# Selective scan in a decoder kernel: two of four chunks of delta u times B go through a spread and a multiply, and a pass's output projection moves behind the next pass's first products

**Profile.** The page is one execution under the profiler, slowest core; times in us unless marked ns, Lnnn a source line. Parts: engine busy times, 40 slices in busy tenths (PEclk is TensorE's granted clock), DMA queues, the critical chain, the costliest instruction groups (busy, mean ns, idle before and its releaser), DMA issues. The chain is left out here.

```text
span 6672.9 us, 80698 instructions
## 1 busy us (share of the span) xinstructions
PE 5776.5 (87%) x32178; PEld 3272.7 (49%) x32178; DVE 3816.1 (57%) x6598; ACT 2841.5 (43%) x4539; POOL 1748.4 (26%) x1876
## 2 busy tenths in 40 slices
PE   7978999998778899989998879995958979799776
PEld 4434444445344575756666563324833444333344
DVE  5656777774654365656565127772247754678512
ACT  5543444441044264646464215662124545366400
POOL 2302333331131062625354002202032222221012
PEclk9989999997889899999999869997979989799888
DMA  1000000000000000000000000002520000000032
GB/s 48 1 3 1 1 1 1 1 1 20 10 18 7 26 1 1 1 1 1 1 1 1 10 39 1 1 1 85 190 72 1 1 16 1 29 1 1 33 103 83
DMA packets 47926, 135.33 MB, mean 20 GB/s; under 512 B 4822, under 2 KB 31990, under 8 KB 41534
## 3 DMA queue, kind: packets, MB, share of 16 engines
q1 hardware_dynamic: 38094, 77.67, 3.4%
q0 software_dynamic: 9456, 52.50, 2.2%
HBM read 99.42 MB, written 31.20 MB: 20 GB/s over the span
## 5 line engine op out<-in xcount | busy, mean ns | idle before, releaser
L73 PE MATMUL PS<-SC 128*128 128x128 f32 (+13 forms) x16624 | 2982.3, 410 | 142.4 <-ACT SC L79 69.4
L79 ACT ACTIVATE SC<-PS 128x1024 f32<-128x1024 f32 (+8 forms) x2581 | 1943.3, 779 | 2241.2 <-PE PS L73 1878.7
L73 PEld LDWEIGHTS PS<-SC 128*128 128x128 f32 (+6 forms) x16624 | 1431.7, 138 | 1473.1 <-issue 604.3
L94 DVE TENSOR_REDUCE SC<-PS 128x1 f32<-128x512 f32 (+5 forms) x2368 | 1516.4, 681 | 615.3 <-PE PS L73 603.1
L82 POOL TENSOR_TENSOR SC<-SC 128x1024 f32<-128x1024 f32 (+3 forms) x892 | 1189.1, 1343 | 1701.9 <-ACT SC L79 1386.6
L73 PE MATMUL PS<-AR 128*128 128x512 f32 (+8 forms) x4286 | 1223.0, 401 | 67.3 <-DVE SC L82 15.2
L76 PE MATMUL PS<-AR,SC 128*104 128x128 bf16 (+3 forms) x4692 | 546.8, 263 | 514.3 <-DVE SC L85 216.2
L73 PEld LDWEIGHTS PS<-AR 128*128 128x128 f32 (+4 forms) x4286 | 661.9, 179 | 508.4 <-issue 318.8
L73 PE MATMUL PS<-SC,AR 128*128 128x512 f32 (+8 forms) x1968 | 777.3, 521 | 38.3 <-DVE SC L82 20.5
L91 DVE TENSOR_TENSOR_SCAN SC<-SC,PS 128x512 f32<-128x512 f32 x512 | 611.0, 1237 | 318.9 <-PE PS L73 284.5
L76 PEld LDWEIGHTS PS<-AR,SC 128*104 128x104 bf16 (+3 forms) x4692 | 426.1, 139 | 728.6 <-issue 406.4
(11 more groups left out here) (72 smaller groups left out, 1817.1 us busy)
## 6 DMA issues: line engine op xcount, KB each, us to landing
xg<-AR SPq DMA_DIRECT2D x20, 512.0 KB, 5.3
SC<-in_pk11e SPq DMA_DIRECT2D x8, 1152.0 KB, 6.5
SC<-in_pk11e SPq DMA_DIRECT2D x8, 1028.0 KB, 5.1
SC<-xg SPq DMA_DIRECT2D x23, 256.0 KB, 3.0
yg<-SC SPq DMA_DIRECT2D x23, 256.0 KB, 2.2
SC<-xg SPq DMA_DIRECT2D x8, 512.0 KB, 6.1
yg<-SC SPq DMA_DIRECT2D x8, 512.0 KB, 3.3
AR<-in_pk SPq DMA_DIRECT2D x2, 1562.0 KB, 8.5
```

The source lines that it names most:

```text
L73: return Step(self.real and self.real.matmul(*a, **k))
L79: return Step(self.real and self.real.activation(*a, **k))
L94: return Step(self.real and self.real.tensor_reduce(*a, **k))
```

**Old kernel.**

- median of 3 runs: 6674.91 us (6674.24 to 6683.78)
- the profiled execution: 6674.7 us, span 6672.9 us
- mean granted TensorE clock: 0.914 of full speed
- TensorE, matmul: 5776.5 us busy, 87% of the span
- VectorE: 3816.1 us, 57%
- ScalarE: 2841.5 us, 43%
- GpSimd: 1748.4 us, 26%

**Computes.**

```python
def _mamba(x, in_proj_w, conv_w, conv_b, x_proj_w, dt_proj_w, dt_proj_b, A_log, D, out_proj_w):
    xz = x @ in_proj_w
    xc, z = jnp.split(xz, 2, axis=-1)
    ...
    xc = jax.nn.silu(xc)
    dbl = xc @ x_proj_w
    dt = dbl[..., :DT_RANK]
    Bm = dbl[..., DT_RANK:DT_RANK + D_STATE]
    Cm = dbl[..., DT_RANK + D_STATE:]
    delta = jax.nn.softplus(dt @ dt_proj_w + dt_proj_b)
    A = -jnp.exp(A_log)
    def step(h, t):
        d_t, B_t, C_t, u_t = t
        h = h * jnp.exp(d_t[..., None] * A) + (d_t * u_t)[..., None] * B_t[:, None, :]
        return (h, jnp.einsum('bdn,bn->bd', h, C_t))
    ...
    y = ys.transpose(1, 0, 2) + xc * D
    y = y * jax.nn.silu(z)
    return y @ out_proj_w
```

**Patch.** In a step, chunks 0 and 2 keep their diagonal product. For chunks 1 and 3, TensorE spreads B to all partitions with one bf16 matmul of 96 rows and 512 columns, as it does for C, and VectorE multiplies the bank by delta u in place (`dve_dB`, a new tensor_tensor that reads and writes PSUM) before the scan. VectorE's order in a step becomes: multiply 1, scan 0, scan 1, multiply 3, scan 2, scan 3. Only chunks 0 and 2 are turned at a pass's start: half the transposes, and 256 columns in place of 512 to copy out. At a pass's end all eight tiles of the output projection come after `pe_delta` of the next pass, and VectorE takes all of them out; the last pass is as it was.

```diff
     def pe_delta(self, e, sq):
                 if c == 0 and sq > 0:
-                    e.wait_ge(K.av, ("6 out", sq - 1, 2 + half))
+                    e.wait_ge(K.av, ("6 z", sq - 1, 1, half))
...
-        if sq > 2:
-            e.wait_ge(K.vv, ("6 turned", sq - 1, 2))
...
     def pe_turn(self, e, sq):
-            for c in range(4):
-                t = e.transpose(K.PS[:, (tb + 4) % 8, 128 * c:128 * c + 128], self.du[:, c, 128 * tb:128 * tb + 128], K.ident)
+            for c in (0, 2):
+                t = e.transpose(K.PS[:, (tb + 4) % 8, 64 * c:64 * c + 128], self.du[:, c, 128 * tb:128 * tb + 128], K.ident)
...
     def pe_dB(self, e, sq, k, g):
         for c in (2 * g, 2 * g + 1):
             x = 4 * k + c
+            bank = 4 + x % 3
             if x >= 3:
                 e.wait_ge(K.vv, ("6 h", sq, *divmod(x - 3, 4)))
-            for j in range(4):
-                t = e.matmul(K.PS[:, 4 + x % 3, 128 * j:128 * j + 128], self.duT[:, 4 * half + j, 128 * c:128 * c + 128],
-                             self.Dg[k % 2][:, 128 * j:128 * j + 128], start=True, stop=True)
+            if c % 2 == 0:
+                for j in range(4):
+                    t = e.matmul(K.PS[:, bank, 128 * j:128 * j + 128], self.duT[:, 4 * half + j, 64 * c:64 * c + 128],
+                                 self.Dg[k % 2][:, 128 * j:128 * j + 128], start=True, stop=True)
+            else:
+                t = e.matmul(K.PS[:, bank, :], bc(self.eye3[0:96, n:n + 1], [96, 128]), self.bcs[0:96, self.half(half)], start=True, stop=True)
             t.then_inc(K.mm, ("6 dB", sq, k, c))
...
     def pe_out(self, e, sq, tiles, on):
         e.wait_ge(K.av, ("6 z", sq, 1, 3))
+        if sq < 3:
+            e.wait_ge(K.av, ("6 BT", sq + 1))
         for i in tiles:
             e.wait_ge(K.vv, ("6 gated", sq, i // 4, 3))
-            if i == 4 and tiles[0] == 4:
+            if i >= 2:
+                e.wait_ge(on, ("6 out", sq, i - 2))
+            elif sq < 3:
                 e.wait_ge(K.vv, ("6 bcs", sq + 1, 1))
                 e.wait_ge(K.av, ("6 dbl", sq + 1, 1))
-            elif i >= tiles[0] + 2:
-                e.wait_ge(on, ("6 out", sq, i - 2))
...
     def pe(self, e):
                 self.pe_before(e, sq + 1)
-                self.pe_out(e, sq, range(0, 4), K.av)
                 self.pe_delta(e, sq + 1)
-                self.pe_out(e, sq, range(4, 8), K.vv)
+                self.pe_out(e, sq, range(8), K.vv)
...
     def act_turned(self, e, sq, half):
-            e.activation(self.duT[:, tb, :], K.PS[:, (tb + 4) % 8, :], ACT.Copy).then_inc(K.av, ("6 duT", sq, tb))
+            e.activation(self.duT[:, tb, 0:256], K.PS[:, (tb + 4) % 8, 0:256], ACT.Copy).then_inc(K.av, ("6 duT", sq, tb))
...
     def act_spread(self, e, sq, k):
-            e.wait_ge(K.mm, ("6 dB", sq, k - 2, 3))
+            e.wait_ge(K.mm, ("6 dB", sq, k - 2, 2))
...
     def act(self, e):
-                self.act_out(e, sq, range(0, 4))
...
     def dve_out(self, e, sq, tiles, own):
-                if sq >= 2:
+                if sq >= 2 and i >= 2:
                     e.wait_ge(K.mm, ("6 turn", sq, i - 2))
...
+    def dve_dB(self, e, sq, k, c):
+        K = self.K
+        bank = K.PS[:, 4 + (4 * k + c) % 3, :]
+        e.wait_ge(K.mm, ("6 dB", sq, k, c))
+        e.tensor_tensor(bank, self.du[:, c, self.half(k // 16)], bank, ALU.mult).then_inc(K.vv, ("6 dB", sq, k, c))
+
+    def dve_scan(self, e, sq, k, c):
+        K = self.K
+        half, n = divmod(k, 16)
+        x = k % 2
+        if k >= 2:
+            e.wait_ge(K.mm, ("6 y", sq, k - 2, c // 2))
+        e.wait_ge(K.mm if c % 2 == 0 else K.vv, ("6 dB", sq, k, c))
+        e.tensor_tensor_scan(out=self.h[x][:, c, :], data0=self.dA[x][:, c, :], data1=K.PS[:, 4 + (4 * k + c) % 3, :],
+                             initial=0.0 if half == 0 else self.hl[:, n, c:c + 1], op0=ALU.mult, op1=ALU.add).then_inc(K.vv, ("6 h", sq, k, c))
+
     def dve_h(self, e, sq, k):
         K = self.K
         half, n = divmod(k, 16)
-        x = k % 2
-        h = self.h[x]
+        self.dve_dB(e, sq, k, 1)
         e.wait_ge(K.av, ("6 dA", sq, k))
         if half == 1:
             e.wait_ge(K.av, ("6 last", sq, n, 1))
...
+        self.dve_scan(e, sq, k, 0)
+        self.dve_scan(e, sq, k, 1)
+        if k == 17:
+            self.dve_y(e, sq, 0)
+        self.dve_dB(e, sq, k, 3)
+        self.dve_scan(e, sq, k, 2)
+        self.dve_scan(e, sq, k, 3)
...
     def dve(self, e):
                 self.dve_before(e, sq + 1)
-                self.dve_out(e, sq, range(0, 4), False)
                 self.dve_delta(e, sq + 1)
-                self.dve_out(e, sq, range(4, 8), True)
+                self.dve_out(e, sq, range(8), True)
                 self.dve_delta_end(e, sq + 1)
```

**Forecast.** TensorE was taken to bound the steps of the four passes. Steps net of step 17 139, pass starts 10 and ways out 9 gave 158 us saved: 6675 - 158 = 6517 us, range 6490 to 6575 (80%).

**After the run.** Faster: a run takes 2.5% less time than it did.

The changed kernel takes 6512.47 us (median of 4 runs, 6508.35 to 6517.5) beside 6677.07 us for the kernel before on the same chip (4 runs): a ratio of 0.975, 95% interval 0.9738 to 0.9762. The profiled execution took 6509.22 us, with a span of 6507.4 us: 165.5 less than the span before.

What follows compares the result with a forecast made beforehand.

Steps and rivals of the forecast that it cites:

- What bounds the kernel: In the steps of the four passes (128 x 7.22 = 924 us) TensorE is the bound, until another engine's work fills the step.
- The step, TensorE: TensorE's work per step falls from 7.22 to 5.88 us; with 0.07 allowed for switching weights, 5.95.
- VectorE: VectorE's scans plus two multiplies take 5.60 us in a first-half step, 5.93 in a second-half one, there taken as 6.0.
- m: Price of one VectorE multiply writing PSUM: taken as 0.60 us, bounded above by the scan's 1.10.
- Step 17: Its four products, 2.70 us, lose the cover of VectorE's idle time; 2.5 us a pass charged.
- The pass's start: Half the transposes and narrower copies save 1.8 us, the second four copies 0.7: 2.5 x 4 = 10 us.
- The way out: Output tiles after the next pass's delta products: 3 us saved a way, 9 us in all, bounds 2 and 15.
- The rival on the slower side: Short gaps between a step's matmuls drop TensorE's clock to 1.2 GHz: 550 us more if throughout; chance 3%.
- signs of being wrong: Multiplies over 0.9 us, clock below 1.00 inside a pass, scans waiting for GpSimd, or a longer way out.
- Dear multiply: In-place multiply on VectorE costs 1.10 us, so VectorE sets steps at 6.60 and 6.93: 6613 us; chance 9%.
- the relay: A chain through four engines (copy of C, last values, GpSimd's product, sum) holds steps near 6.6: 6582 us; chance 7%.
- it moves nothing: TensorE does not set the step, so the change gains nothing; chance 1%.

**Why the prediction was right.**

The forecast of 6517 us and its range, 6490 to 6575, held: 6512.47, faster. By its steps:

- **What bounds the kernel** was right: relieved of two diagonal chunks, TensorE sped the steps up until VectorE was level, and going one chunk further or less far lost 65 or 73 us.
- **The step, TensorE.** 5.88 by rows was exact; the 0.07 added by choice for the switch of weights doesn't exist. **VectorE**: m was taken as 0.60 and is 0.58 to 0.60; the second half runs at 5.88, not 6.0. Together 14 x 0.07 + 16 x 0.12 = 2.9 us a pass too careful. This was the mis-sized term.
- **Step 17**: 2.5 forecast, 2.64 measured. Per pass without clock falls S to G gives 227.77 - 189.65 = 38.1 us. Of it 0.1 belongs to the pass's start (next line), so the steps give 38.0 where 34.8 were forecast; what the 2.9 leave of that is a step of 7.23 before, not 7.22, and the end of the last step.
- **The pass's start**: 2.5 each; 1.92 in T to S for the 1.8 of the sum. The 0.7 for the second four copies didn't come: from the first scan to that of step 2 go 12.24 us in the first pass, before 12.38, so 0.14.
- **The way out**: TensorE's delta ends 26.24 us after the last Silu (2605.42 - 2579.18), before 36.13: 9.9 sooner, within the 7.3 to 11.6. Eight tiles take 2621.50 - 2605.42 = 16.08 us, before 9.17: the 6.9 forecast. Left 3 on the first way, as said; the second gave 3.9, and the third 6.4, where 3 was too low. 13.1 in place of 9, inside the bounds 2 and 15. Beside the old steps the same move gave half as much, for which the prediction has no term, so there is some luck in this one.
- **Not foreseen**: the clock at the pass's starts. It cost 3 passes 2.75, 1.75 and 2.65 us, 7.2 in all. The rival on the slower side had the mechanism (gaps, then the lower level) but looked for it in the steady steps, where the clock stayed at 1.00. Its evidence, was the start of the fourth pass. The same trace has the fall at the starts of the first two passes, without a cost there (S to G 227.77 and 227.76, as in the others):

```profile
2350.00:2354.00 4.00, 3.12 (x16) 3.12 (x17) 2.54 (x3) 4.00 (x11) 0.00 (x0) 0.57 0.00 0
2681.00:2685.00 4.00, 3.83 (x18) 3.14 (x19) 3.24 (x3) 4.00 (x11) 0.00 (x0) 0.57 0.00 0
```

The change thinned that very place, which the prediction didn't ask about. One of its own signs of being wrong, a clock below 1.00 inside a pass, thus came, and for that step it was wrong, by the 7.2 us. The Trainium skill's page "TensorE: Matmul & The Clock Gate", in its section on a second failure mode, tells of short idle moments between groups of matmuls that swing the clock; the trace agrees for steps 0 to 2 of a pass (0.50) and not for the steps after them (1.00).

The sum closes: steps and step 17 4 x 38.0 = 152, starts 8, ways 13, falls -7: 166 us, the 166.1 of the ledger, where the forecast was 158. Its mechanism was right; that it came so near in number is partly luck, since the errors (steps 13 too careful, starts 2 too high, ways 4 too low, 7 of falls not seen) partly cancelled. *Dear multiply* fell at 679 ns, *the relay* because no scan waited for GpSimd and the steps moved with TensorE's and VectorE's work in the runs with one and three spreads, *it moves nothing* by the ratio.

**What to carry to other kernels.**

Moving work from a full engine to an idle one pays until both are full; the start-to-start times of like instructions, not their durations, say where that is, and here they gave every steady step measured to 0.07 us. Then ask what the relieved engine does where it is not full: at a pass's start less work per step let TensorE's clock fall for longer than before, which four useless products in the gaps prevented; and look at every pass of the trace before taking one for all. And put work that an in-order queue holds back behind a string of short waits in between them, but follow what waits for it next.

**What the runs showed of the hardware beyond that.**

VectorE multiplies in place in PSUM at 679 ns for 128x512, where one that read PSUM and wrote elsewhere took 692. With three spreads TensorE's clock held at 1.00 over 50 us with 44.41 busy in short gaps, but it fell in the same pass at step 17, in stretches with 2.76 and 2.19 of 4 us busy, and in the kernel after at a pass's start, after 4 us with 1.97 busy. A clock at 1.00 at the beginning of step 0 didn't carry over into step 1. A fall to a mean of 0.88 over 14 us cost nothing in S to G, one to 0.63 up to 2.75 us.
